# A two-stage attention kernel on Trainium2: context rows are loaded one step earlier, at the head of the SyncE queue's step

## The chip, the cores and the metric

The kernel runs on one core of one Trainium2 chip. The metric is the device time of one execution in microseconds (us). TensorE is called PE, VectorE DVE, ScalarE ACT, GpSimd POOL and SyncE SP, as in the profile.

## The reference, cut to what matters

x has 32 sequences of 256 rows of width 256, and ctx has the same shape. Four layers follow one another, each added to x behind a tanh gate: a shared-key attention over ctx (stage A), a quantised feed-forward layer (stage B), a second shared-key attention (stage C), and a layer of causal attention with experts (stages D and E). The change touches A and C:

```python
def L0_xattn(q, ctx):              # stage A; q = layernorm(x)
    qp = heads(q @ Wq + bq)        # 16 heads of 16
    kp = ctx @ Wk + bk             # one key head for all
    vp = ctx @ Wv + bv
    return merge(softmax(qp @ kp.T) @ vp) @ Wo + bo

def L1_xattn(q, ctx):              # stage C
    qp = q @ Wq.T
    idx = argmax(qp @ ctx.T, axis=-1)        # nearest context row of each query row
    mk, mv = split(ctx[idx] @ Wkv.T)         # keys and values of the rows picked
    return merge(softmax(heads(qp) @ mk.T / 4) @ mv) @ Wc.T
```

## The kernel before

x stays in SBUF through stages A to D (x_all). The method mqa(kind) emits stage A or stage C. Both work on one sequence of 256 rows at a time (called a row below, number b, 0 to 31), in a pipeline of steps i. Each engine has its own instruction stream, written out by hand as a string of items (PAIR_PE, PAIR_ACT, PAIR_DVE, PAIR_POOL by stage, PAIR_SP for both); the function step goes through the string and emits each item for the step. Steps 0 and 1 and the last four are unrolled, the rest is a loop of two steps a turn.

In step i the items belong to different rows:

- p0, p1, ... prepare row i+2. p0 transposes the normalised rows, p1 (L874) makes the queries. In A, p2 (L877, L880) makes keys and values from the context. In C, p2 (L884) multiplies queries and context; DVE then finds the nearest context row (MAX8, FIND_INDEX8, a one-hot row: L743 to L756); p4 (L892) projects the context, p3 turns the one-hot rows, p5 (L895, L898) picks keys and values. These items exist for steps 0 to 29, for p exists only where row i+2 does.
- x0 to x7 hold the scores of row i+1 in one orientation (for the row maxima, s0 to s15 on DVE, L765) and of row i, or of row i-1 for the first four, in the other (for the exponentials, t0 to t15 on ACT, L664).
- NM1- and NM0 carry the negated row maxima to the layout in which they are a row of the stacked query tile: POOL splits them, PE transposes them, ACT copies them, SP stores them to DRAM and loads them back (load1-, load0).
- v0 and v1- (L956) multiply exponentials and values; T0, T1-, OT-, PR- finish the row.

The queries also go through DRAM: POOL splits them in a high and a low part (split), SP stores them (store, two transfers, then a wait for their landing) and loads them back in four quarters, q0, q1, q2 in step i for row i+2, and q3- in step i for row i+1. Scores x0 wait for q0 and q1 of their row, x4 for q2 and q3.

The context tile CTX has two buffers, used in turn. The SP item ctx loads 256 KB of transposed context for one row; it waits until the keys of the row two before it are written (kf_ready, counted up by ACT's copy of the key item, p2 in A and p5 in C), since the buffer's readers are done by then. PE waits for the load at p2 (ctx_in). The prologue loads rows 0 and 1. PSUM has two banks for all items but the scores (w_bank), taken in turn, and three each for the two orientations of scores.

SP's string is PAIR_SP = "NM1- q3- load1- ctx store q0 NM0 q1 load0 q2". SP works in order, so each item waits for those ahead of it. The orders of the other engines that matter here are printed below at the head of the kernel: in C, PE has p0 x0 p1 x1 NM1- p2 v1- x2 p4 x3 x4 p3 T1- x5 p5 v0 x6 NM0 OT- x7 T0 PR-, and ACT has p5 v0 t8 NM0 in this sequence; in A, PE has NM1- behind x0 and p2 behind x4, and ACT has p2 t6 OT- t7 NM0.

Of the kernel before, what the change touches and what calls it, by code (L numbers as in the profile page):

```python
# [27 lines left out]
def sl(i, n):  # L28
    return bass.ds(i, n)
# [18 lines left out]
    "A": "split bias ones stationary neg_max0 keys neg_max1",  # L48
    "C": "ones split stationary neg_max0 keys neg_max1",
}  # L50
PAIR_SP = "NM1- q3- load1- ctx store q0 NM0 q1 load0 q2"


MHA_PE = "x0 NM1- T0- x1 v1- x2 p3 T1- x3 p0 x4 p4 x5 p5 OT- x6 p1 NM0 x7 p2 v0 PR-"
# [4 lines left out]
class Kernel:  # L59
# [161 lines left out]
    def mqa(self, kind):  # L221
# [4 lines left out]
        with ExitStack() as c:  # L226
# [86 lines left out]
            def there(i, x):  # L313
                if not isinstance(i, int):
                    return True
                if x == "NM1-":
                    return 0 <= i < B
                if x[-1] == "-":
                    return 1 <= i <= B
                if x[0] == "x":  # L320
                    return -1 <= i < B
                if x[0] == "t" or x in ("v0", "T0"):
                    return 0 <= i < B
                if x[0] == "s" or x in ("NM0", "NM1"):
                    return -1 <= i < B - 1
                if x == "N":
                    return -3 <= i < B - 3
                return -2 <= i < B - 2
# [22 lines left out]
            def at(s, d):  # L351
                i, j, n = s
                return i + d, j + (n + d) // 2, (n + d) % 2
# [24 lines left out]
            def known(b, least):  # L378
                return not (isinstance(b, int) and b < least)
# [12 lines left out]
            def started(i):  # L392
                return i, i // 2, i % 2
# [6 lines left out]
            def _(sp):  # L400
# [14 lines left out]
                def ctx(s):  # L415
                    b, j, n = s
                    if known(b, 2):
                        sp.wait_ge(kf_ready, b - 1)
                    sp.dma_start(CTX[:, n, :, :], a["ctx_t"][sl(b, 1)].rearrange("o (c p) s -> p (o c) s", p=P)).then_inc(ctx_in[n], 16)

                def stored(i, k):

                    if isinstance(i, int) and i > B - 2:
                        return 64 * (B - 2) + 112 + 16 * k
                    if isinstance(i, int) and i == B - 2:
                        return 64 * i + 80 + 16 * (2 if k == 3 else k)
                    return 16 * (4 * i + (5, 6, 8, 9)[k])

                def store(s, done):
                    b, _, n = s  # L430
                    sp.wait_ge(qs_ready, 2 * b + 2)
                    sp.dma_start(self.q_rows[n][:, 0:2], QS[:, n].bitcast(F32)).then_inc(rows_out, 16)
                    sp.dma_start(self.q_rows[n][:, 2], QS[:, n, 0].bitcast(F32)).then_inc(rows_out, 16)
                    sp.wait_ge(rows_out, done)

                def stack(s, quarter):
                    b, j, n = s
                    m, pair = quarter // 2, quarter % 2
                    if known(b, 2):
                        sp.wait_ge(st_ready, 4 * (8 * (j - 1) + (4 * n + quarter + 1)))  # L440
                    heads = self.q_rows[n].rearrange("(e h d) k m s -> e m (d k) h s", e=2, h=4)
                    for e in range(2):
                        sp.dma_start(QST[64 * e:64 * e + 3 * DK, n, 4 * m + 2 * pair:4 * m + 2 * pair + 2].bitcast(F32),
                                     heads[e, m, :, 2 * pair:2 * pair + 2]).then_inc(q_in[m], 16)

                def max_store(s, x):
                    m = int(x[2])
                    freed(sp, s, x)
                    sp.dma_start(self.nm_rows[m], NMT[:, m]).then_inc(rows_out, 16)

                def max_load(s, m, done):
                    b, j, n = s
                    if known(b, 1):
                        sp.wait_ge(nm_in, 64 * (b - 1) + (32 * m + 64))
                    elif m:
                        sp.wait_ge(nm_in, 32)
                    if known(b, 2):
                        sp.wait_ge(st_ready, 8 * (4 * (j - 1) + (2 * n + m + 1)))
                    sp.wait_ge(rows_out, done)
                    rows = self.nm_rows[m].rearrange("(e k h) s -> e k h s", e=2, k=2)  # L460
                    for e in range(2):
                        first = 64 * e + 3 * DK
                        sp.dma_start(QST[first:first + 2, n, 4 * m:4 * m + 4].bitcast(F32), rows[e]).then_inc(nm_in, 16)

                def item(x, s):
                    i = s[0]
                    if x == "ctx" and there(i, "p0"):
                        ctx(at(s, 2))
                    elif x == "store" and there(i, "p0"):
                        store(at(s, 2), stored(i, 2))  # L470
                    elif x in ("q0", "q1", "q2") and there(i, "p0"):
                        stack(at(s, 2), int(x[1]))
                    elif x == "q3-" and there(i, "NM0"):
                        stack(at(s, 1), 3)
                    elif x in ("NM0", "NM1-") and there(i, x):
                        max_store(s, x)
                    elif x == "load1-" and there(i, "NM1-"):
                        max_load(s, 1, stored(i, 1))
                    elif x == "load0" and there(i, "NM0"):
                        max_load(at(s, 1), 0, stored(i, 3))  # L480

                def prologue():
                    for b in range(2):
                        ctx(started(b))
                    store(started(0), 32)
                    for quarter in range(4):
                        stack(started(0), quarter)
                    store(started(1), 64)
                    for quarter in range(3):
                        stack(started(1), quarter)  # L490
                    item("NM0", started(-1))
                    max_load(started(0), 0, 80)

                def step(s):
                    for x in PAIR_SP.split():
                        item(x, s)

                steps(sp.Fori, prologue, step, lambda s: None)

            @block.gpsimd  # L500
# [2116 lines left out]
```

## Time and profile before

| | |
|---|---|
| median of 3 runs | 4248.48 us (4246.8 to 4254.8) |
| the profiled execution | 4250.52 us |
| its span, first to last instruction | 4248.7 us |
| mean granted TensorE clock | 0.926 of full speed |
| PE busy | 3703.6 us (87%) |
| DVE busy | 2328.5 us (55%) |
| ACT busy | 1912.4 us (45%) |
| POOL busy | 940.1 us (22%) |

By the first and last instructions of their tiles, stage A lies at about 40 to 670 us, B up to 1094, C from 1094 to 2118, D up to about 3000 and E to the end. Steps in the middle of a stage repeat with the same times to a few hundredths of a microsecond, so one step stands for all. In the timeline a row gives start, busy time, engine, line, operation, tiles and count; a bracket gives the idle time ahead of it and what ended it.

### The profile page before, as it was taken

The numbers are of one execution on the slowest core, as the hardware profiler recorded it, in microseconds if no ns is written. First come the engines' busy times: TensorE is split into PE (matmuls) and PEld (weight loads), VectorE is DVE, ScalarE is ACT, GpSimd is POOL, SyncE is SP. The second block draws the span as 40 slices with busy tenths as digits, with TensorE's granted clock in tenths as the row PEclk, the third lists the DMA queues.
The fourth block names the chain that finished last, engine by engine and source line by source line (L and its number), as shares of the span: only waits on it lengthen the run. The fifth ranks groups of instructions, "written<-read, shape, count | busy, mean of one in ns | idle before, by whom it ended". The sixth has DMA issues, their size and how long they took to land. (4 is left out here: it accounts for less than half of the span.)

```text
span 4248.7 us, 78893 instructions
## 1 busy us (share of the span) xinstructions
PE 3703.6 (87%) x24660; PEld 2656.0 (63%) x24682; DVE 2328.5 (55%) x5371; ACT 1912.4 (45%) x3548; POOL 940.1 (22%) x2422
## 2 busy tenths in 40 slices
PE   5999994666677777787789999999899999999999
PEld 3666662444454545454446666666688888888888
DVE  5777775999455545555446666665433333333333
ACT  2666664888243434344445555555322222222231
POOL 2334430000121212121145555555100000000000
PEclk8999997888688888888889999999899999999999
DMA  4333330000111211111100000000200000000000
GB/s 151 101 104 105 105 95 27 1 0 0 54 59 58 67 58 65 60 63 62 44 1 23 22 20 20 20 20 26 87 30 16 15 30 15 27 18 15 30 15 16
DMA packets 160501, 185.12 MB, mean 44 GB/s; under 512 B 17936, under 2 KB 140816, under 8 KB 160400
## 3 DMA queue, kind: packets, MB, share of 16 engines
q1 hardware_dynamic: 160400, 183.82, 13.4%
q8 instruction: 58, 0.95, 0.1%
q14 instruction: 43, 0.35, 0.0%
HBM read 106.16 MB, written 77.59 MB: 43 GB/s over the span
## 5 line engine op out<-in xcount | busy, mean ns | idle before, releaser
L664 ACT ACTIVATE c_exps<-psum 128x512 f32<-128x512 f32 x512 | 282.2, 596 | 380.3 <-PE psum L931 380.1
L765 DVE TENSOR_REDUCE a_neg_max<-psum 128x2 f32<-128x512 f32 x512 | 328.1, 686 | 116.9 <-PE psum L913 112.2
L765 DVE TENSOR_REDUCE c_neg_max<-psum 128x2 f32<-128x512 f32 x512 | 333.1, 686 | 88.7 <-PE psum L913 87.6
L1452 DVE TENSOR_REDUCE d_neg_max<-psum 128x2 f32<-128x256 f32 (+1 forms) x512 | 261.1, 552 | 202.5 <-PE psum L1591 200.4
L1353 ACT ACTIVATE d_exps<-psum 128x512 f32<-128x512 f32 (+1 forms) x512 | 223.4, 488 | 224.0 <-PE psum L1618 222.5
L2543 PE MATMUL psum<-e_hidden_l,e_e_l_high 128*128 128x512 f32 x1024 | 321.0, 395 | 2.7 <-issue 2.7
L884 PE MATMUL psum<-c_ctx,c_q 128*128 128x256 f32 x256 | 116.0, 632 | 202.1 <-DMA c_ctx<-in_ctx_t_dram 200.6
L664 ACT ACTIVATE a_exps<-psum 128x512 f32<-128x512 f32 x512 | 278.2, 594 | 6.2 <-PE psum L931 6.2
L2484 DVE SCALAR_TENSOR_TENSOR e_y<-psum,wts,e_y 128x192 f32<-128x192 f32 x256 | 107.0, 418 | 246.6 <-PE psum L2562 246.6
L526 POOL TENSOR_TENSOR c_pool_dump<-c_pool_hold 128x1 f32<-128x1 f32 x288 | 56.3, 195 | 783.3 <-PE psum L956 481.5
L2543 PEld LDWEIGHTS psum<-e_hidden_l,e_e_l_high 128*128 128x128 f32 x1024 | 192.8, 188 | 48.1 <-issue 3.1
L884 PEld LDWEIGHTS psum<-c_ctx,c_q 128*128 128x128 f32 x256 | 78.4, 321 | 227.6 <-issue 185.8
L1591 PE MATMUL psum<-d_k_by_parity,d_q_high_low 32*128 32x256 f32 (+1 forms) x1536 | 207.8, 374 | 0.0
L1615 PE MATMUL psum<-d_q_by_parity,d_k_stationary 32*128 32x512 f32 (+1 forms) x1536 | 205.8, 371 | 0.0
L2449 DVE CAST e_hidden_l<-e_hidden_f 128x512 fp32r<-128x512 f32 x160 | 72.0, 450 | 238.0 <-ACT e_hidden_f L2347 238.0
L2543 PE MATMUL psum<-e_hidden_l,e_e_l_low 128*128 128x512 f32 x512 | 202.0, 394 | 0.0
L2347 ACT ACTIVATE e_hidden_f<-psum 128x512 f32<-128x512 f32 x160 | 94.3, 599 | 224.4 <-PE psum L2543 220.8
L743 DVE COPY c_hold<-psum 128x1 f32<-128x1 f32 x32 | 5.1, 158 | 300.3 <-PE psum L884 300.3
L2562 PE MATMUL psum<-e_out_weights,e_hidden_e_up 128*128 128x192 f32 x1024 | 169.1, 326 | 0.0
L2562 PEld LDWEIGHTS psum<-e_out_weights,e_hidden_e_up 128*128 128x128 f32 x1024 | 166.1, 190 | 0.0
L2543 PE MATMUL psum<-e_xt,e_e_w_high 128*128 128x512 f32 x512 | 160.5, 394 | 0.0
L956 PE MATMUL psum<-c_exps,c_v_ones 128*32 128x512 f32 x1024 | 149.7, 709 | 3.7 <-issue 3.7
(382 smaller groups left out, 9037.3 us busy)
## 6 DMA issues: line engine op xcount, KB each, us to landing
a_q_stacked<-q_high_low SPq DMA_DIRECT2D x256, 96.0 KB, 2.2
c_q_stacked<-q_high_low SPq DMA_DIRECT2D x256, 96.0 KB, 2.2
q_high_low<-a_q_high_low SPq DMA_DIRECT2D x32, 512.0 KB, 2.7
q_high_low<-c_q_high_low SPq DMA_DIRECT2D x32, 512.0 KB, 2.7
x_all<-in_x_dram SPq DMA_DIRECT2D x4, 2048.0 KB, 15.9
a_ctx<-in_ctx_t_dram SPq DMA_DIRECT2D x32, 256.0 KB, 2.8
q_high_low<-a_q_high_low SPq DMA_DIRECT2D x32, 256.0 KB, 2.9
c_ctx<-in_ctx_t_dram SPq DMA_DIRECT2D x32, 256.0 KB, 2.7
```

What stands on the lines that cost most here:

```text
L664: s_.activation(EX[:, exp_slot(t)], st_bank[bank(n, t)], ACT.Exp).then_inc(exp_done, 1)
L765: v.tensor_reduce(NM[:, m, :, e, h], sc_bank[bank(n, u)].rearrange("p (t k) -> p t k", t=2), AX.X, ALU.max, negate=True).then_inc(sc_used, 1)
L884: i = mm(w[:, t * S:(t + 1) * S], QF[:, n, cc, t * P:(t + 1) * P], CTX[:, n, cc], start=cc == 0, stop=cc == DC - 1)
L956: i = mm(w_bank[f][32 * r:32 * r + 32, :], VP[:, n, k, :], EX[:, 8 * half + 4 * k + r, :], start=k == 0, stop=k == 1)
L1353: s_.activation(EX[:, 4 * m + r, cols], st_bank[bank(n, t)][:, 0:256 if k else 512], ACT.Exp).then_inc(exp_done, 1)
L1452: v.tensor_reduce(NM[:, :, t, r, m], sc_bank[bank(n, u)][:, 0:512 if t else 256].rearrange("p (e k) -> p e k", e=2), AX.X, ALU.max, negate ...
L1591: i = mm(out, QS[rows, n, x, m, t * P:(t + 1) * P], KE[rows, y, m, :, 0:keys], start=False, stop=k == 2, skip_group_check=True)
L1615: mm(out, KT[rows, x, m, c * P:(c + 1) * P], QE[rows, y, m, :, first:S], start=False, stop=False, skip_group_check=True)
L2347: s_.activation(TMP[:, TMP_SLOT[n][k]], ring[at % RING], ACT.Gelu).then_inc(blk_used, 1)
L2484: v.scalar_tensor_tensor(Y[:, t, M0:D], ob[m % 2], self.WTS[:, sl(4 * g + t, 1), e], Y[:, t, M0:D], ALU.mult, ALU.add).then_inc(o_used, 1)
L2543: i = mm(ring[at % RING], WT[name][x][:, cc, b * P:(b + 1) * P], rhs, start=cc == 0 and k == 0, stop=cc == chunks[name] - 1 and k == 2)
L2562: i = mm(ob[m % 2], PLAIN[src][:, cc, t * P:(t + 1) * P], WO[name][:, cc], start=cc == 0, stop=cc == 3)
```

## The change

The item ctx moves from the fourth place of SP's step to the first, and loads row i+3 in place of row i+2. Its wait follows the row: kf_ready for row i+1. It exists where row i+3 does (the name "N" has that range in the function there). The prologue loads row 2 as well, behind the store of row 0's queries; there the load waits for the keys of row 0.

```diff
-PAIR_SP = "NM1- q3- load1- ctx store q0 NM0 q1 load0 q2"
+PAIR_SP = "ctx NM1- q3- load1- store q0 NM0 q1 load0 q2"
...
                 def item(x, s):
                     i = s[0]
-                    if x == "ctx" and there(i, "p0"):
-                        ctx(at(s, 2))
+                    if x == "ctx" and there(i, "N"):
+                        ctx(at(s, 3))
...
                     for b in range(2):
                         ctx(started(b))
                     store(started(0), 32)
+                    ctx(started(2))
                     for quarter in range(4):
                         stack(started(0), quarter)
```

## Rows read from the trace of the kernel before

**Rows 1.** The page, part 5: costliest groups; busy, mean ns | idle ahead, releaser.
```profile
L884 PE MATMUL psum<-c_ctx,c_q 128*128 128x256 f32 x256 | 116.0, 632 | 202.1 <-DMA c_ctx<-in_ctx_t_dram 200.6
```

**Rows 2.** Waits of PE, 1095 to 2120 us: total us, times, longest.
```profile
PE psum L884 <- DMA c_ctx<-in_ctx_t_dram: 200.6, 30, 6.9
```

**Rows 3.** Timeline of PE in one step of stage C.
```profile
1516.40 1.99 PE L874 MATMUL psum<-c_xnt,c_wq 128*128 128x256 f32 x8
...
1519.00 0.39 PE L993 MATMUL psum<-ident_f,c_neg_max_parts 128*16 128x128 f32 x2
1526.07 3.75 PE L884 MATMUL psum<-c_ctx,c_q 128*128 128x256 f32 x8 [6.69 <-DMA c_ctx<-in_ctx_t_dram]
1529.76 2.72 PE L956 MATMUL psum<-c_exps,c_v_ones 128*32 128x512 f32 x16
...
1539.50 1.92 PE L956 MATMUL psum<-c_exps,c_v_ones 128*32 128x512 f32 x16
```

**Rows 4.** Timeline of SP's DMA issues, same step: NM0, q2, q3, context, store.
```profile
1512.24 0.31 SPq L449 DMA_DIRECT2D neg_max_rows<-c_neg_max_t  x1
...
1514.45 0.79 SPq L443 DMA_DIRECT2D c_q_stacked<-q_high_low  x2
...
1521.28 0.80 SPq L443 DMA_DIRECT2D c_q_stacked<-q_high_low  x2
...
1523.21 0.41 SPq L419 DMA_DIRECT2D c_ctx<-in_ctx_t_dram  x1
1535.02 0.35 SPq L432 DMA_DIRECT2D q_high_low<-c_q_high_low  x1
```

**Rows 5.** The context tile of stage C: time from issue to landing.
```profile
DMA to landing us min/median/max: 2.6/2.7/4.4
```

**Rows 6.** Stretches: length, busy PE, PEld, DVE, ACT, POOL, clock, DMA share, GB/s.
```profile
1511.34:1519.40 8.06, 8.03 (x52) 5.92 (x50) 6.87 (x15) 4.75 (x11) 0.89 (x5) 1.00 0.17 53
...
1519.40:1526.07 6.67, 0.00 (x0) 0.03 (x1) 1.00 (x2) 1.40 (x4) 0.00 (x0) 0.63 0.29 74
...
1526.07:1532.41 6.34, 6.34 (x26) 3.02 (x26) 2.44 (x11) 0.00 (x0) 0.00 (x0) 0.58 0.00 0
...
1532.41:1542.03 9.62, 9.40 (x79) 6.41 (x75) 6.12 (x13) 6.34 (x13) 5.41 (x16) 1.00 0.28 102
...
100.00:590.00 490.00, 476.80 (x3426) 305.77 (x3418) 368.50 (x752) 322.71 (x667) 202.19 (x565) 1.00 0.32 104
```

**Rows 7.** Timelines of ACT and DVE in the same step.
```profile
1519.01 1.57 ACT L664 ACTIVATE c_exps<-psum 128x512 f32<-128x512 f32 x3
1520.44 0.36 ACT L692 ACTIVATE c_neg_max_t<-psum 16x256 f32<-16x256 f32 x1
...
1531.93 0.62 DVE L756 TENSOR_SCALAR c_onehot<-c_iota,c_ixf 128x256 bf16<-128x256 f32 x2
```

**Rows 8.** Timelines of SP and PE in one step of stage A.
```profile
410.15 0.42 SPq L419 DMA_DIRECT2D a_ctx<-in_ctx_t_dram  x1
...
414.41 1.13 PE L877 MATMUL psum<-a_ctx,a_wkv_by_row 128*128 128x256 f32 x4
```

**Rows 9.** Timelines of SP, PE and ACT in the prologues of C and A.
```profile
1113.96 3.65 SPq L443 DMA_DIRECT2D c_q_stacked<-q_high_low  x8
...
1136.82 1.01 PE L913 MATMUL psum<-c_k_moving,c_q_stacked 48*128 48x256 f32 x5
...
1118.81 0.38 ACT L649 ACTIVATE c_k<-psum 128x256 f32<-128x256 f32 x1 [3.70 <-PE psum L898]
...
56.74 3.65 SPq L443 DMA_DIRECT2D a_q_stacked<-q_high_low  x8
...
61.53 0.61 PE L913 MATMUL psum<-a_k_moving,a_q_stacked 48*128 48x256 f32 x5
```

**Rows 10.** Timeline of PE near the end of stage A.
```profile
636.96 3.67 PE L986 MATMUL psum<-a_wo,a_o_t 128*128 128x256 f32 x8
```

## Prediction

> **What bounds the kernel now.** I began with the page's costliest groups [rows 1]: of all instructions of TensorE (PE) only one group stands idle for long ahead of it, the second stage's product of queries and context at L884: 202.1 us, 200.6 of them put down to the DMA that fills the context tile. The view of waits counts them [rows 2]: 30 times, at most 6.9 us. 30 is the number of steps that hold the item p2. The timeline of one step shows the place [rows 3]: NM1- starts at 1519.00, PE then does nothing for 6.69 us, and the 8 matmuls of p2 start at 1526.07. SP's timeline shows why [rows 4]: the context load is issued at 1523.21, fourth in SP's step, behind the store of the row maxima (which waits for ScalarE's, ACT's, copy of NM1-), q3 and load1. It takes 2.7 us to land [rows 5]: 1523.21 + 2.7 = 1525.9, and p2 starts 0.2 us later. So this load, not the query tile, ends the wait. All other engines stand too: in the 6.67 us of the stall VectorE (DVE) is busy 1.00 us, ACT 1.40, POOL 0.00 [rows 6]. The stall therefore lies wholly on the path.
>
> It costs more than its idle time. The granted clock is 1.00 (2.4 GHz) in the 8.06 us ahead of the stall, 0.63 in it, 0.58 in the 6.34 us behind it (mostly 1.2 GHz), and 1.00 again in the 9.62 us after that [rows 6]. The 8 matmuls of p2 take 3.75 us, the 8 of the same shape of p1 (L874) 1.99 us; the 16 of v1- take 2.72 us, the 16 of v0 1.92 us [rows 3].
>
> The first stage has the same order in SP's step but no such wait: its load is issued at 410.15 and its p2 starts at 414.41 [rows 8], since NM1- stands far ahead of p2 in PE's order there. PE is busy 476.8 of 490.0 us of it at clock 1.00 [rows 6].
>
> **Removed: the wait of p2 in stage C.** The load for row i+3 goes out at the head of SP's step i, and p2 uses it in step i+1. SP gets there when q2 of the step before is issued: 1514.45 + 0.79 = 1515.24 [rows 4]; landing 2.7 us later [rows 5] is about 1518, and the reader is p2 of the next step, over 20 us on. Gain: 200.6 us idle. The first of the 30 is covered by the load that the prologue now issues.
>
> **Given back by the clock.** If PE no longer stands, nothing in the step lowers the clock. p2: the group took 116.0 us for 32 items [rows 1]; at 1.99 us each it is 63.7, so 52.3 us. v1-: 2.72 - 1.92 = 0.80 us in the 29 steps that have it and a wait, 23.2 us. Sum: 200.6 + 52.3 + 23.2 = 276.1 us. Per step: 6.69 + 1.76 + 0.80 = 9.25, from 8.06 + 6.67 + 6.34 + 9.62 = 30.69 us [rows 6] to 21.4.
>
> **What is late next.** If p2 starts at 1526.07 - 6.69 = 1519.38, it ends at 1521.37. The p1 copy that gives it its queries ends by 1519.01, where ACT's next exponentials start [rows 7]. v1- needs three exponentials, done at 1519.01 + 1.57 = 1520.58, and the bank that the copy of NM1- frees at 1520.44 + 0.36 = 1520.80 [rows 7]: 0.57 us to spare. q3 (the last quarter of the queries, needed at x4) is issued at 1521.28 [rows 4]; x4 comes behind p2, v1-, x2, p4 and x3, not before 1525. q1, load0 and q2 are issued ahead of the context load in the new order as well, so it holds up none of them. After v1- everything hangs on v1- with the lags of today and moves with it. One lag doesn't: the search for the nearest row on DVE ends at 1531.93 + 0.62 = 1532.55, 2.79 us after the end of p2 (1529.76) [rows 3, 7]. Slow v1- hid 2.72 of it; fast v1- hides 1.92, and 0.87 us are left to x2 and the 8 matmuls of p4. x2 and x3 need only banks whose reductions were done before p2, or the one after the search, so I take 0; uncovered it is 0.87 x 30 = 26 us.
>
> **Added: SP's wait at the head of its step.** The load waits until row i+1 has its keys (the buffer's readers are then done). Behind it on SP stand the store of NM1-, q3 and load1, for which PE's x4 and x6 wait. The wait costs nothing: SP has just passed NM0 of the step before (issued 1512.24 [rows 4]), which waits for an ACT copy that stands behind the key copy in ACT's order, in both stages. What is left is the issue itself, 0.41 us [rows 4], at 1515.24, a spell in which SP issues nothing until NM1- (q3, right behind it, goes at 1521.28). Taken from its old place it leaves SP waiting for POOL's split (store at 1535.02, 11.4 us after the context issue ended [rows 4]); 0.
>
> **Stage A.** No wait of PE there to remove; the load moves to an idle spell of SP again. I take 0, with bounds of -3 and +6 us: at most about 0.1 us a step either way from transfers that overlap otherwise, and the prologue.
>
> **Prologues.** The third load now stands ahead of the 8 stack loads of row 0 and waits for the keys of row 0. In C these loads went out at 1113.96; now they wait until the keys are written (1118.81 + 0.38 = 1119.19), and with 0.41 us for the context and 3.65 us for their own issues they are out by 1123.3, over 13 us before the first scores (1136.82) [rows 9]: 0. In A they go out at 56.74 and the first scores start at 61.53 [rows 9]; the 0.41 us of issue, and at worst 2.7 us of transfer, come between: 0 to 3 us once. I take 0.5.
>
> **The sum.** The profiled execution took 4250.5 us (span 4248.7); 4250.5 - 276.1 = 3974.4. The median of the runs shown is 2.0 us lower (4248.5), so 3972.4, and with the half microsecond of the prologue 3973 us.
>
> **Rivals.**
> (a) *The search becomes late next.* For it: 2.79 us of DVE work now against 1.92 us of v1-. Against: x2 and p4 lie between. 0.87 us a step: 3973 + 26 = 3999 us.
> (b) *Only the idle time comes back.* Then the slow clock has another cause than the stall, the kind of matmuls in p2 and v1- for instance. Time 4248.5 - 200.6 = 4048 us. For it: only those two items are slow in each step. Against: v0 has the same shapes as v1- at 1.92 us, and the clock falls within the stall itself [rows 3, 6].
> (c) *Slower: the clock falls in the denser step.* Place: the whole of C. PE has short gaps at bank hand-overs there, and at the end of stage A, where gaps of that kind occur, 8 matmuls that take 1.99 us elsewhere took 3.67 [rows 10]. Price: each microsecond of full-clock work run at half costs about one more; the gain of 9.25 us a step is gone once 9.25 of its 21.4 us of work run at 1.2 GHz. If all did, the step would be near 42.8 us, 12.1 more than before, and 4248.5 + 30 x 12.1 = 4612 us. Against it: 490 us of stage A at 1.00 with the same items, and the 17.7 us of each step of C outside the stall at 1.00 [rows 6].
> The Trainium skill, TensorE: Matmul & The Clock Gate, section A second HAM failure mode: psum-queue depth-cycling, tells of a kernel in which PE idled briefly between groups as it cycled through banks, so that its clock went back and forth. By that rule (c) would come true here; rows 6 speak against it, as the granted clock stays at 1.00 over just such hand-overs.
> (d) *The change doesn't do what it says*: SP reaches the head of its step too late, or the wait for the keys holds it, so the load still lands behind NM1-. About 4248 us. Against: it would have to be 20 us late.
>
> **How the numbers follow.** Forecast 0.76, (a) 0.14, (b) 0.06, (c) 0.02, (d) 0.02. A difference within 0.2%, 8.5 us, is about what a measurement of this kernel can't tell from no change. Forecast, (a) and (b) are all faster: 0.96; (d) is the same: 0.02; (c) is slower: 0.02. The forecast alone holds 3973 with -3 and +6 for stage A, with 6.6 us less if the 0.22 us that PE idles in each step behind v1- (9.62 less 9.40 [rows 6]) were to go too, and 3 us for the spread of the runs: 3960 to 3982. (a) with the same +6 and +3 ends at 4008. That is the range, 3960 to 4008; it leaves out (b), (c) and (d), 0.10.
>
> **What would show it.** Right: no wait on the context DMA at L884, p2 near 1.99 us and v1- near 1.92 us in each step, clock 1.00 throughout, step 21.4 us, context issues right behind q2, and a stage A of the same length. (a): DVE's search or ACT ahead of a new PE wait of 0.5 to 1 us in x3, x4 or v1-. (b): L884 at 3.75 us without a gap. (c): clock below 1.00 in C's steps. Wrong in the main thing: any wait of several microseconds at p2 or x4.

## The result and the profile after

The changed kernel took 3979.9 us (median of 4 runs, 3968.2 to 3985.5) against 4248.8 us: a ratio of 0.9361, 95% interval 0.9338 to 0.9385. The forecast was 3973 us, range 3960 to 4008. The profiled execution took 3985.5 us, its span 3983.7.

The page of the changed kernel, part 2: PE's busy tenths and the granted clock in 40 slices of about 100 us. Stage C fills slices 12 to 19; the six in its middle, 13 to 18, are as full as stage A's, and its first and last hold the prologue and the end of the pipeline.

```profile
PE   4999997566679999996999999998999999999999
PEclk8999997788879999998899999998999999999999
```

The tile of the context rows: the group of L884 (now L885), nanoseconds of one matmul, shortest, median and longest. The median was 634 before.

```profile
L885 PE MATMUL psum<-c_ctx,c_q x256: 379/379/766, 1106.9 to 1777.2; 128*128 128x256 f32 x128
```

All waits of PE from 1200 to 1740 us of the changed kernel. What answers to [rows 2] is gone, here and in the rest of stage C; only this row is left, 0.22 us a step.

```profile
PE psum L932 <- ACT c_exps L665: 5.5, 25, 0.2
```

Timeline of PE in one step of stage C, the step of [rows 3]: p1, NM1-, p2, v1-, the second product of x4, v0.

```profile
1411.01 1.99 PE L875 MATMUL psum<-c_xnt,c_wq 128*128 128x256 f32 x8
...
1413.61 0.39 PE L994 MATMUL psum<-ident_f,c_neg_max_parts 128*16 128x128 f32 x2
1413.87 1.97 PE L885 MATMUL psum<-c_ctx,c_q 128*128 128x256 f32 x8
1415.76 1.92 PE L957 MATMUL psum<-c_exps,c_v_ones 128*32 128x512 f32 x16
...
1420.65 0.50 PE L932 MATMUL psum<-c_q_stacked,c_k_stationary 50*128 50x512 f32 x1 [0.22 <-ACT c_exps L665]
...
1424.72 1.93 PE L957 MATMUL psum<-c_exps,c_v_ones 128*32 128x512 f32 x16
```

p2 follows NM1- at once, and p2 and v1- take 1.97 and 1.92 us in place of 3.75 and 2.72.

SP's timeline of that step, as in [rows 4]: q2, the context load, q3, the store of the queries.

```profile
1409.06 0.79 SPq L443 DMA_DIRECT2D c_q_stacked<-q_high_low  x2
1410.52 0.41 SPq L419 DMA_DIRECT2D c_ctx<-in_ctx_t_dram  x1
...
1415.88 0.81 SPq L443 DMA_DIRECT2D c_q_stacked<-q_high_low  x2
...
1420.39 0.34 SPq L432 DMA_DIRECT2D q_high_low<-c_q_high_low  x1
```

The load stands right behind q2, and q3 is still held by NM1- alone.

Stretches of the changed kernel, columns as in [rows 6]: one whole step of stage C, and stage A.

```profile
1409.72:1431.02 21.30, 21.06 (x150) 14.14 (x148) 16.34 (x40) 12.49 (x26) 6.45 (x20) 1.00 0.28 89
...
100.00:590.00 490.00, 476.71 (x3419) 305.84 (x3418) 368.50 (x749) 322.34 (x667) 198.38 (x558) 1.00 0.32 103
```

A step takes 21.30 us instead of 30.69, PE is busy 21.06 of them, and stage A is what it was. Timelines of ACT and DVE in the same step, as in [rows 7]:

```profile
1413.62 1.57 ACT L665 ACTIVATE c_exps<-psum 128x512 f32<-128x512 f32 x3
1415.05 0.36 ACT L693 ACTIVATE c_neg_max_t<-psum 16x256 f32<-16x256 f32 x1
...
1417.73 0.17 DVE L754 CAST c_ixf<-c_ix 128x2 f32<-128x2 uint32 x1
1417.93 0.62 DVE L757 TENSOR_SCALAR c_onehot<-c_iota,c_ixf 128x256 bf16<-128x256 f32 x2
```

The profiled spans, divided by stage, show where the time went. Here stage C begins when SP issues the load of its weights, stages D and E begin where the one before ends, C and D end with the last row statistics on DVE, and E ends with the span. In microseconds:

| | before | after |
|---|---|---|
| up to the start of C | 1094.5 | 1093.4 |
| stage C | 1023.0 | 749.3 |
| stage D | 881.8 | 876.8 |
| stage E | 1249.4 | 1264.2 |

Stage C gave 273.7 us. Stage E, where nothing was changed, took 14.8 us more. A part of that is time in which PE waited for nothing that the profile shows ("issue"). The waits of PE and the instruction queue of the changed kernel:

```profile
PE psum L2544 <- issue: 8.8, 5, 2.2
```

```profile
q8 instruction: 85, 1.39, 0.1%
```

Before, the same row counted 2 waits and 3.6 us, and the queue that fetches instructions moved 58 packets in place of 85. The stretch 3220 to 3720 us, all of it inside stage E, has PE busy 491.2 of 500.0 us, where the kernel before had 500.0 of 500.0 in 3500 to 4000. These waits make 5.2 of the 14.8 us. The rest is PE's busy time, which is 9.6 us longer for the same matmuls. Stretches with the columns of [rows 6]: stage E before, stage E after, and 20 us of it with two of these waits.

```profile
2999.30:4248.70 1249.40, 1229.79 (x5984) 1058.12 (x5984) 441.88 (x1099) 344.26 (x540) 15.44 (x19) 0.99 0.08 26
```

```profile
2719.50:3983.70 1264.20, 1239.38 (x5984) 1063.72 (x5984) 442.62 (x1099) 344.42 (x540) 15.16 (x19) 0.99 0.08 26
...
3350.00:3370.00 20.00, 16.99 (x68) 13.52 (x67) 8.07 (x16) 5.46 (x8) 0.00 (x0) 0.83 0.28 82
```

There the granted clock is 0.83, and in the first 25 us of the stage it is 0.59, where it was 0.66 before. So the longer busy time goes with a lower clock; what brings the waits about is not shown.

### The profile page after: what moved, and what is told of

The parts are those of the page before. It is cut to its first block and busy times, and to the rows that moved or that the text cites. A ratio compares the mean times of both kernels' runs of the same rounds, so it can differ in the third digit from the quotient of the medians.

```text
span 3983.7 us, 78917 instructions
## 1 busy us (share of the span) xinstructions
PE 3640.3 (91%) x24682; PEld 2626.5 (66%) x24682; DVE 2326.5 (58%) x5371; ACT 1911.8 (48%) x3548; POOL 942.2 (24%) x2422
## 5 line engine op out<-in xcount | busy, mean ns | idle before, releaser
L932 PE MATMUL psum<-c_q_stacked,c_k_stationary 50*128 50x512 f32 x512 | 142.7, 492 | 8.8 <-ACT c_exps L665 8.7
L1616 PEld LDWEIGHTS psum<-d_q_by_parity,d_k_stationary 32*128 32x128 f32 x1536 | 116.9, 184 | 47.7 <-issue 37.3
L1221 POOL TENSOR_TENSOR d_pool_dump<-d_pool_hold 128x1 f32<-128x1 f32 x320 | 62.1, 194 | 361.8 <-PE psum L1619 141.3
```

What stands on the lines that cost most here:

```text
L932: mm(st_bank[bank(n, u)], KB[rows, n, c * P:(c + 1) * P], QST[rows, n, first:first + 2].rearrange("p h q -> p (h q)"), start=True, stop=Tr ...
L1616: mm(out, KT[rows, x, m, c * P:(c + 1) * P], QE[rows, y, m, :, first:S], start=False, stop=False, skip_group_check=True)
```

## Experiments

**One part alone: the place, or the row.** The first kernel moves the load to the head of SP's step but still loads row i+2. The second loads row i+3 from the old place.

```diff
 # e1_head_only, against the kernel before
-PAIR_SP = "NM1- q3- load1- ctx store q0 NM0 q1 load0 q2"
+PAIR_SP = "ctx NM1- q3- load1- store q0 NM0 q1 load0 q2"
```

> The load is moved to the head of SP's step but still fetches row i+2, the row that p2 of this very step reads. Theory (the wait is only a matter of when the load is issued): it goes out at the moment SP has issued q2, 4.1 us ahead of p2, and lands 2.7 us later, 1.4 us before p2 wants it, so no wait is left and the time is that of the full change, 3975 to 3985 us. Rival (the lead of a whole step is what pays): part of the wait stays, 1 us or more in each of 30 steps, and with it perhaps a slow p2, so 4010 us or more.

```diff
 # e2_early_only, against the changed kernel
-PAIR_SP = "ctx NM1- q3- load1- store q0 NM0 q1 load0 q2"
+PAIR_SP = "NM1- q3- load1- ctx store q0 NM0 q1 load0 q2"
```

> The load fetches row i+3 but stays in its old place behind load1 in SP's step. Theory: it is issued just after p2 of step i starts and is read by p2 of step i+1, some 18 us after it has landed; no wait, 3975 to 3985 us. Rival (the place at the head matters too, for what follows on SP): a new wait of PE in stage A or C, more than 3990 us.

Measured: 3973.1 us (3966.2 to 3978.6) and 3975.7 us (3971.0 to 3980.9), ratios 0.9340 and 0.9350, beside 0.9366 (0.9343 to 0.9389) of the full change on the same chip. Either half alone gives the whole gain. The timelines of SP and PE in the first kernel:

```profile
1428.20 0.41 SPq L419 DMA_DIRECT2D c_ctx<-in_ctx_t_dram  x1
...
1432.03 1.97 PE L884 MATMUL psum<-c_ctx,c_q 128*128 128x256 f32 x8
```

and of PE and SP in the second:

```profile
1428.63 1.97 PE L885 MATMUL psum<-c_ctx,c_q 128*128 128x256 f32 x8
...
1432.56 0.41 SPq L419 DMA_DIRECT2D c_ctx<-in_ctx_t_dram  x1
```

At the head, the load goes out 3.8 us ahead of the p2 that reads it; with a landing time of 2.8 us that leaves 1.0 us. In every second step it leaves less: the load before this one was issued at 1407.41 and its p2 started at 1410.75, 3.3 us later. Once in the middle of the stage it was not enough. Waits of PE from 1200 to 1740 us in the first kernel:

```profile
PE psum L884 <- DMA c_ctx<-in_ctx_t_dram: 0.6, 1, 0.6
```

In the old place with row i+3 the load goes out behind p2 and has the rest of the step. The lead of a whole step is margin: between 1200 and 1740 us it was worth 0.6 us once.

**A partial move.** Against the kernel before:

```diff
 # e3_second_place
-PAIR_SP = "NM1- q3- load1- ctx store q0 NM0 q1 load0 q2"
+PAIR_SP = "NM1- ctx q3- load1- store q0 NM0 q1 load0 q2"
```

> The kernel before, with the load of row i+2 moved from the fourth to the second place of SP's step: behind the store of NM1-, ahead of q3 and load1. It is then issued where q3 stood, at about 1521.28 instead of 1523.21 in the step shown, and lands near 1524.0. Theory (the wait is the landing time less the 1519.38 at which PE could start): the wait falls from 6.7 to about 4.7 us in each of 30 steps, 58 us less: 4192 us with p2 and v1- as slow as before, down to 4116 us if the shorter stall no longer lowers the clock. Rival (what stands behind NM1- isn't what delays the load): wait and time as before, 4248 us.

Measured: 4195.2 us against 4244.9, ratio 0.9883 (0.9866 to 0.9900). Timeline of PE, p2 in two steps and v1- behind each:

```profile
1416.40 3.75 PE L884 MATMUL psum<-c_ctx,c_q 128*128 128x256 f32 x8 [5.03 <-DMA c_ctx<-in_ctx_t_dram]
1420.09 1.92 PE L956 MATMUL psum<-c_exps,c_v_ones 128*32 128x512 f32 x16
...
1444.92 3.75 PE L884 MATMUL psum<-c_ctx,c_q 128*128 128x256 f32 x8 [5.30 <-DMA c_ctx<-in_ctx_t_dram]
1448.60 2.99 PE L956 MATMUL psum<-c_exps,c_v_ones 128*32 128x512 f32 x16
```

The wait follows the place on SP: 6.7 us became 5.0 and 5.3, a little more than the 4.7 of the estimate. The clock still falls in it, and p2 is slow each time; in every second step the clock is back before v1-, which is fast again (0.50 from 1416.40 to 1420.09, 1.00 from there to 1422.00).

**The clock apart from the wait.** Here PE is kept busy through the stall with work that is thrown away; the load stays late.

```diff
 # e4_filler, against the kernel before; stage C, PE, item p2
-                        pe.wait_ge(ctx_in[n], 16 * (j + 1))
-                        if gathered:
-                            freed(pe, s, "p1")
+                        if not gathered:
+                            pe.wait_ge(ctx_in[n], 16 * (j + 1))
...
+                    if gathered and k == 2:
+                        freed(pe, s, "p1")
+                        for r in range(3):
+                            for m in range(2):
+                                for cc in range(DC):
+                                    mm(w[:, m * S:(m + 1) * S], Wq[:, cc, m * P:(m + 1) * P], XNT[:, cc], start=cc == 0, stop=cc == DC - 1)
+                        pe.wait_ge(ctx_in[n], 16 * (j + 1))
```

> The kernel before, with three more copies of p1's product on PE (24 matmuls, into the bank that p2 then overwrites) between NM1- and p2's wait in stage C: some 5.8 us of work in the 6.7 us stall. The load comes as late as before. Theory (p2 and v1- are slow only because PE stood still): the clock stays at 1.00, the 8 matmuls of p2 take 1.99 us instead of 3.75 and v1- 1.92 instead of 2.72, so 53 + 23 = 76 us less in spite of the added work: 4172 us. Rival (b), the slow clock belongs to these items or their data: no change, 4248 us.

Measured: 4184.2 us against 4244.9, ratio 0.9853 (0.9834 to 0.9871). Timeline of PE:

```profile
1418.90 5.42 PE L873 MATMUL psum<-c_xnt,c_wq 128*128 128x256 f32 x24
1425.69 1.99 PE L890 MATMUL psum<-c_ctx,c_q 128*128 128x256 f32 x8 [1.37 <-DMA c_ctx<-in_ctx_t_dram]
1427.61 1.92 PE L962 MATMUL psum<-c_exps,c_v_ones 128*32 128x512 f32 x16
```

With 24 matmuls more and the load as late as ever, p2 and v1- are at full speed. The context loads are issued every 28.1 us in place of 30.7: the 2.6 us of the forecast (1.76 + 0.80). The whole, 60.7 us, fell 15 us short of 76. About 10 of them are the added work in the two preparations of the prologue, 5.4 us each, where there is no stall to fill: p2 of the first step starts 75.1 us into the stage instead of 65.0. The other 5 are not explained. Rival (b) falls: the same items on the same data run at full speed once PE doesn't stand ahead of them.

**How far the next thing is.** Rival (a) said that DVE's search for the nearest row is next, at 0.87 us a step. One more pair of MAX8 was put into the search:

```diff
 # e7_search_one_more, against the changed kernel; stage C, DVE
+                    for r in range(1):
+                        for t in range(2):
+                            v.max(MXD[:, 2 * r + t], w[:, t * S:(t + 1) * S])
                     for t in range(2):
                         i = v.max(MX[:, t], w[:, t * S:(t + 1) * S])
```

> The changed kernel with one more pair of MAX8 in DVE's search for the nearest row in stage C, results dumped: 0.7 us more of DVE ahead of s4 in each step. The fast v1- left the search 0.87 us uncovered, which I took to be hidden by x2 and p4. Theory (x3's second product, some 0.8 us behind s4 in the changed kernel, is the first to feel it): up to 0.2 us a step, 0 to 6 us in all. Rival (a) (the search is already what PE waits for next): all 0.7 us show, 21 us more than the changed kernel, about 4000 us.

Measured: 4110.7 us (4105.1 to 4121.5), ratio 0.9678, some 130 us above the changed kernel. Neither theory had that: over 30 steps, 0.7 us of DVE cost 4.4 us a step. Timelines of DVE, POOL and PE in one step:

```profile
1426.48 0.47 DVE L758 CAST c_ixf<-c_ix 128x2 f32<-128x2 uint32 x1
1426.98 1.71 DVE L761 TENSOR_SCALAR c_onehot<-c_iota,c_ixf 128x256 bf16<-128x256 f32 x2
...
1427.00 1.27 POOL L552 TENSOR_TENSOR c_q_high_low<-c_q,c_q_high_low 128x512 fp32r<-128x512 f32 x1
...
1429.34 0.50 PE L918 MATMUL psum<-c_k_moving,c_q_stacked 48*128 48x256 f32 x3 [1.05 <-DVE c_neg_max L770]
...
1430.53 0.79 PE L918 MATMUL psum<-c_k_moving,c_q_stacked 48*128 48x256 f32 x3 [0.22 <-DVE c_neg_max L770]
```

and the stretches behind such a wait (that of the step before) and up to the next, then three steps of the stage, each from the end of its first wait to that of the next:

```profile
1402.06:1413.36 11.30, 11.09 (x51) 6.45 (x49) 4.93 (x11) 3.19 (x7) 2.66 (x9) 0.55 0.19 70
...
1413.36:1428.01 14.65, 14.58 (x101) 10.07 (x97) 11.81 (x28) 8.27 (x17) 2.73 (x9) 1.00 0.22 63
```

```profile
1299.78:1322.53 22.75, 21.41 (x148) 14.21 (x149) 18.28 (x42) 12.72 (x27) 6.42 (x20) 1.00 0.25 84
...
1322.53:1346.84 24.31, 22.97 (x148) 15.23 (x148) 18.18 (x42) 12.75 (x27) 6.42 (x20) 0.93 0.24 78
...
1346.84:1374.35 27.51, 26.17 (x148) 16.79 (x149) 18.28 (x42) 12.98 (x27) 6.42 (x20) 0.81 0.22 69
```

Three things follow one another. DVE's last operations of the search, pushed 0.7 us later, run beside POOL's split of the queries. The conversion of the indices takes 0.47 us instead of 0.17, and the one-hot rows 1.71 us instead of 0.62: the first of them ends only just after POOL's operation (1427.00 + 1.27 = 1428.27) and the second needs its 0.4 us after that. So 0.7 us have become about 2 us by the time the reductions start. PE then waits 1.05 and 0.22 us in x3 and x4 for these reductions. And behind the wait the granted clock falls, in the stretch shown to 0.55, mostly its lower level of 1.2 GHz, for 11.3 us.

The third thing doesn't always follow. The same two waits recur in all 28 steps between 1190 and 1925 us. In 4 of them the clock stays at 1.00 and the step takes 22.8 us, 1.45 more than the changed kernel's 21.30: that is what the waits alone cost. In 5 the clock falls for a short time and the step takes 24.3 us. In the other 19 it takes 27.3 to 27.5 us, so there the clock costs 4.7 us more, three times the waits. Which of the two waits lowers the clock, or whether it takes both, is not shown.

The Trainium skill, SBUF — State Buffer, section Who interferes with whom, says that a VectorE operation in a two-port mode (tensor_scalar can be one) and a GpSimd operation exclude each other for a whole instruction, and whichever comes second waits. By that rule one of the two must wait, and the trace agrees in the lengths: the one-hot rows take 1.71 us, and POOL's operation keeps its 1.27 us. Which of them came first can't be told from start times of 1426.98 and 1427.00. That section of the Trainium skill adds that DVE's tensor_reduce doesn't take part on trn2; the trace has the reductions at their usual length throughout.

To tell the overlap from the delay, a pair of MAX8 of the same length, on a tile in SBUF, was put behind the one-hot rows:

```diff
 # e8_pair_after_onehot, against the changed kernel; stage C, DVE
                         i = v.tensor_scalar(OH[:, t], IOTA[:], IXF[:, t:t + 1], None, ALU.is_equal)
                     i.then_inc(prep_step, 1)
+                    for t in range(2):
+                        v.max(MXD[:, t], IOTA[:])
```

> One more pair of MAX8 on DVE in stage C was dear where it stood ahead of the one-hot rows (step 27.5 us against 21.3): the one-hot operations then took 1.71 us instead of 0.62, POOL's split ran at the same time, PE stood 1.05 us in x3, and the granted clock fell to 0.55 for the 11 us after it. Here the same pair (input in SBUF, results dumped) stands behind the one-hot rows, so DVE has the same 0.7 us more ahead of s4, but the one-hot rows keep their time. Theory (the overlap of one-hot and split is what makes it dear): the one-hot stays near 0.62 us, PE waits 0 to 0.3 us, the clock stays at 1.00, 0 to 9 us more than the changed kernel (3968 to 3995 us). Rival (any 0.7 us ahead of s4 does it, by the delay alone): a step of 22 us or more, over 4000 us.

Measured: 3980.1 us (3974.9 to 3991.2), ratio 0.9366 (0.9340 to 0.9392), that of the changed kernel. Timeline of DVE, and the stretch 1200 to 1740:

```profile
1419.79 0.62 DVE L758 TENSOR_SCALAR c_onehot<-c_iota,c_ixf 128x256 bf16<-128x256 f32 x2
1420.33 0.74 DVE L761 MAX8 c_mx_dump<-c_iota 128x8 f32<-128x256 f32 x2
```

```profile
1200.00:1740.00 540.00, 535.11 (x3740) 357.10 (x3738) 424.98 (x1037) 316.17 (x655) 161.98 (x500) 1.00 0.27 89
```

The one-hot rows keep their 0.62 us, no wait in x3 appears, and the time is unchanged. So 0.7 us more of DVE's work are free behind the one-hot rows and cost 130 us ahead of them. The changed kernel itself has already moved up to that edge. Tile of the split queries, POOL's first operation on them, before and after:

```profile
L548 POOL CAST c_q_high_low<-c_q x32: 606/612/612, 1108.7 to 2054.9; 128x512 fp32r<-128x512 f32 x32
```

```profile
L549 POOL CAST c_q_high_low<-c_q x32: 604/738/739, 1107.1 to 1780.3; 128x512 fp32r<-128x512 f32 x32
```

v1- is 0.8 us shorter, POOL starts its split that much sooner after the search began, and its cast now starts while the one-hot rows are still running; there POOL is the second, and loses 0.13 us for which no wait of PE appears.

**Stage A, and the scatter.** The change in stage C alone, twice, and the full change two more times:

```diff
 # e6_only_c and e11_only_c_again, against the changed kernel
-PAIR_SP = "ctx NM1- q3- load1- store q0 NM0 q1 load0 q2"
+PAIR_SP = {
+    "A": "NM1- q3- load1- ctx store q0 NM0 q1 load0 q2",
+    "C": "ctx NM1- q3- load1- store q0 NM0 q1 load0 q2",
+}
...
-                    if x == "ctx" and there(i, "N"):
+                    if x == "ctx" and gathered and there(i, "N"):
                         ctx(at(s, 3))
+                    elif x == "ctx" and not gathered and there(i, "p0"):
+                        ctx(at(s, 2))
...
-                    ctx(started(2))
+                    if gathered:
+                        ctx(started(2))
...
-                    for x in PAIR_SP.split():
+                    for x in PAIR_SP[kind].split():
```

> The change in stage C alone; stage A keeps the old order, the old row and the old prologue. Theory (stage A has no wait on the load, moving it there is free): the time of the full change, 3968 to 3985 us, with stage A as long as before. Rival (the move helps or harms in A): more than 5 us off the full change, with PE waits in stage A that differ.

> The changed kernel itself, for two questions. Its profiled execution lost about 15 us in stage E, where nothing was changed: 1264.2 us against 1249.4, with 41 instruction fetches against 14 and PE waits of about 2 us put down to issue. Theory 1: this comes and goes from execution to execution, so stage E differs here (1249 to 1265 us) and the times spread by some 15 us. Theory 2: it belongs to the program, and stage E is 1264 us again. In stage C both expect steps of 21.3 us.

> The change in stage C alone, again, on the same chip as the full change. Theory (the move in stage A is free; the full change only had more executions with dear instruction fetches in stage E): stage A, C and D the same within 5 us, and the times differ only as stage E does. Rival (the move costs something in A): stage A longer in the full change by 5 us or more.

> The full change once more, beside the change in stage C alone. Theory: 3968 to 3986 us, a spread of some 15 us, stage A as in the other.

Each line is one kernel, its median and range, and the stages and fetch packets of its profiled execution:

| | median us (range) | C | D | E | fetch packets |
|---|---|---|---|---|---|
| full change | 3979.9 (3968.2 to 3985.5) | 749.3 | 876.8 | 1264.2 | 85 |
| again (e5) | 3983.1 (3969.2 to 3986.0) | 739.6 | 882.4 | 1248.1 | 58 |
| third (e12) | 3979.1 (3964.8 to 3986.6) | 755.3 | 877.5 | 1254.4 | 67 |
| C alone (e6) | 3966.9 (3965.3 to 3968.5) | 742.4 | 879.9 | 1248.0 | 58 |
| C alone again (e11) | 3968.8 (3960.0 to 3978.9) | 743.3 | 876.0 | 1252.8 | 67 |

Stage A's stretch from 100 to 590 us has PE busy 476.7 and 477.2 us in two executions of the full change, 477.2 and 476.8 in the two of C alone, at clock 1.00. The same program took 1248.1, 1254.4 and 1264.2 us for stage E, with 58, 67 and 85 fetch packets, so the 15 us belong to the execution and not to the change. Packets and waits don't go together strictly: the kernel before, with 58 packets, had 3.6 us of such waits, and the second execution (e5), with as many, had none. Stage C varies too, 739.6 to 755.3, at an unchanged step in its middle. All of that is again PE's busy time and the clock: 699.0, 709.3 and 715.6 us busy at a granted clock of 0.97, 0.95 and 0.94 in the shortest, the middle and the longest. In the profile of the full change both p2 of the prologue take 3.75 us, where they took 1.97 before.

The medians of C alone are 10 to 16 us lower; the intervals of the two on the same chip overlap (0.9312 to 0.9358 and 0.9323 to 0.9369). The time up to the start of C is 1093.4, 1097.3 and 1094.4 us with the move in stage A, 1093.6 and 1091.4 without it, 1094.5 before. Whether the move in stage A costs anything is not settled by the runs; the middle of stage A shows nothing.

**A version that takes the last wait away.** In stage C PE still waits 0.22 us at x4. p3 can run there:

```diff
 # e9_p3_before_x4, against the changed kernel; e10_only_c_p3, the same with the change in C alone
-    "C": "p0 x0 p1 x1 NM1- p2 v1- x2 p4 x3 x4 p3 T1- x5 p5 v0 x6 NM0 OT- x7 T0 PR-",
+    "C": "p0 x0 p1 x1 NM1- p2 v1- x2 p4 x3 p3 x4 T1- x5 p5 v0 x6 NM0 OT- x7 T0 PR-",
```

> The changed kernel with PE's items p3 and x4 exchanged in stage C. In each step PE reaches x4's second product 0.22 us before ACT has freed its bank, and the trace shows 0.60 us from the first product to the second where 0.35 would do. p3 (0.24 us, its one-hot rows are ready 1.5 us earlier) fits into that gap. Theory: 0.2 us a step, 30 steps, 6 to 8 us faster than the changed kernel (about 3972 us). Rival: the bank then comes free no earlier and the scores of x4 run later, so DVE's reductions or T1- take the gain back: no difference.

> Change in stage C alone, and p3 ahead of x4 there. Theory: the 0.16 us a step that the exchange gave in the profile, 5 us less than the change in stage C alone: about 3962 us. Rival: no difference that runs can tell, 3967 us.

Measured: 3968.8 us (3964.3 to 3973.9), ratio 0.9337 (0.9314 to 0.9359), and 3966.6 us (3960.8 to 3971.6), 0.9324 (0.9304 to 0.9344). In the first trace the wait is gone from 1200 to 1740 us (one of 0.8 us for stacked queries appears once), PE is busy 538.8 of 540.0 us there where the changed kernel had 533.8, and two steps take 42.25 us instead of 42.61. That is 0.18 us a step, 5 us in all. The runs can't tell it: the second, against the change in C alone on the same chip, is 2 us lower with overlapping intervals. The first is 14 us below the full change on its chip, again with overlapping intervals, and is no lower than the change in C alone, although it moves the load in stage A as well.

## Why the prediction came out as it did

- **The wait at p2.** Right. It was ended by the load, the load was late by its place on SP, and all of it was on the path. Moving the load part of the way took part of it (e3), either half of the change all of it but one wait of 0.6 us (e1, e2).
- **The clock.** Right, and shown apart from the wait: filling the stall gives back 2.6 us a step (e4). The step came out at 21.30 us for 21.4. The 23.2 us for v1- were too many: 0.80 us was the loss in the step shown, and in the early steps of the kernel before v1- took 1.92 to 2.56 us. Over the 29 steps the excess was 20.2 us.
- **What is late next.** The margins held but were thinner than written. v1- had 0.57 us to spare by my count; in the trace it starts at 1415.76, 0.35 us after the copy of NM1- ends (1415.05 + 0.36 = 1415.41).
- **The price of rival (a) was wrong.** It is the term that failed: "uncovered it is 0.87 x 30 = 26 us" took a late search to cost its own lateness. 0.7 us of it cost 4.4 us a step, 130 us in all (e7): the lateness brings the one-hot rows under POOL's split, and behind the wait that follows the clock falls in most steps. Had the search been 0.7 us longer, the time would have been 4111 us, far outside the range. The range held because the case didn't occur, not because its bound was good.
- **SP's new wait, the two prologues.** The load is issued behind q2, in every second step 0.67 us later than at once; no PE wait came of it. In the prologue of C the stack loads went out by 1124.2 us, ahead of first scores at 1139.69. In that of A the first scores waited for them, as the prediction allowed for with half a microsecond:

```profile
61.09 0.58 PE L914 MATMUL psum<-a_k_moving,a_q_stacked 48*128 48x256 f32 x5 [0.30 <-DMA a_q_stacked<-q_high_low]
```

In two more executions the same wait was 0.6 and 0.9 us; before there was none.
- **Stage A.** PE's busy time is unchanged within 0.5 us in 490. It was taken at 0; the runs leave it open whether the whole kernel pays some microseconds for the move there.
- **The sum.** 276.1 us forecast; stage C gave 273.7 in the profiled execution and 283.4 in the second. Stage E added 14.8 us in the first and took off 1.3 in the second. That scatter was not in the prediction, which put 3 us for the spread of the runs beside three runs of the kernel before that lie within 8 us; the changed kernel spreads over 17 to 22 us. The 7 us between 3973 and 3979.9 lie within it, so that the sum came out so close is in part luck.
- **Rival (c).** The clock stayed at 1.00 over gaps of 0.22 us in every step. In e7, with waits of 1.05 and 0.22 us for score banks, it went back and forth in 24 of 28 steps. The Trainium skill, TensorE: Matmul & The Clock Gate, section A second HAM failure mode: psum-queue depth-cycling, tells of such a clock. By that account, the trace of the changed kernel doesn't agree in the middle of stage C (1.00 from 1200 to 1740 us); that of e7 does.
- **Rival (d)** fell with the context row of SP's timeline: the load goes out at 1410.52, ahead even of the p2 of the same step.

## What to carry to other kernels

When TensorE stands for a transfer, first ask when the transfer is issued and behind what it stands in its queue: here one place in an order was enough, and the extra buffer lead bought little but margin. Price a TensorE stall with the slow matmuls behind it (here 2.6 us on top of 6.7), and price the next stall the same way, since a rival that "costs only its lateness" can cost six times that (131 us here for 21). And when an engine is made faster, look at which other engine's operation now overlaps: a search that had stood clear of GpSimd's work now touches it, and 0.7 us more would have cost half of the gain.

## What the runs showed that I had not expected

- Two one-hot operations of VectorE took 1.71 us instead of 0.62 beside a GpSimd operation of 1.27 us, and 0.7 us more of the same engine's work was free or cost 130 us by which side of them it stood on.
- Waits of 1.05 and 0.22 us within 1.2 us of each other were followed by 11.3 us at a granted clock of 0.55 in most steps, but in 4 of 28 the same waits left it at 1.00, and the step was 4.7 us shorter. A single wait of 0.22 us a step left it at 1.00 throughout.
- The same program fetched 58, 67 or 85 packets of instructions, with 0 to 5 waits of TensorE of up to 2.3 us in its last stage, 1248 to 1264 us long.
